# Row statistics moved to earlier places in VectorE's order, and more buffer slots in the last stage of a graph network with a routed FFN

**Profiler page.** The page is one execution under the profiler, slowest core; times in us unless marked ns, Lnnn a source line. Parts: engine busy times, 40 slices in busy tenths (PEclk is TensorE's granted clock), DMA queues, the critical chain, the costliest instruction groups (busy, mean ns, idle before and its releaser), DMA issues.

```text
span 438.7 us, 11187 instructions
## 1 busy us (share of the span) xinstructions
PE 348.4 (79%) x2285; PEld 280.7 (64%) x2285; DVE 294.9 (67%) x1458; ACT 228.6 (52%) x704; POOL 305.5 (70%) x339
## 2 busy tenths in 40 slices
PE   3889885877787766375889989889889898999991
PEld 2667774776676656254768777777777777844430
DVE  4587999999998996437557666766655555520664
ACT  2779886888799764311333343343343333422752
POOL 6534777677777777777767777777777757770665
PEclk9999999899999986559999999999999999999998
DMA  8823654444455564978766677777777777417984
GB/s 240 299 81 94 206 177 160 146 169 168 160 170 188 169 226 135 327 231 228 210 217 193 192 209 223 207 215 219 210 223 202 226 206 203 117 38 293 398 315 143
DMA packets 61683, 88.10 MB, mean 201 GB/s; under 512 B 10213, under 2 KB 40859, under 8 KB 61490
## 3 DMA queue, kind: packets, MB, share of 16 engines
q1 hardware_dynamic: 30786, 43.45, 33.5%
q0 software_dynamic: 10720, 25.32, 15.8%
q10 hardware_dynamic: 20112, 18.63, 14.2%
HBM read 55.61 MB, written 32.73 MB: 201 GB/s over the span
## 4 chain that ended last, share of the span: by engine, by line
DVE 25%; PE 25%; ACTq 18%; issue 12%; ACT 9%; DMA 3%; POOL 1%; DVEq 1%; POOLq 0%
PE psum L1395 6%; ACTq L659 6%; ACTq L313 5%; PE psum L1384 5%; ACTq L312 5%; ACT hid L664 4%; ACT xn L594 3%; PE psum L1435 2%; PE psum L1436 2%; DVE i L918 2%; DVE xmid L832 2%; PE psum L1297 2%; DVE st L846 2%; PE psum L1287 2%; DMA out_dram<-xrow 1%
## 5 line engine op out<-in xcount | busy, mean ns | idle before, releaser
L504 POOL DMA_INDIRECT token_y<-yb,xb x143 | 142.8, 998 | 48.3 <-issue 36.0
L478 POOL DMA_INDIRECT sorted_x<-xrow,rows x128 | 123.2, 962 | 43.4 <-issue 37.2
L664 ACT ACTIVATE hid<-psum,b_sb 128x256 f32<-128x256 f32 (+1 forms) x188 | 69.5, 420 | 129.3 <-PE psum L1395 59.6
L1395 PE MATMUL psum<-w_sb,hid 128*128 x572 | 85.5, 287 | 13.2 <-ACT hid L664 12.4
L1395 PEld LDWEIGHTS psum<-w_sb,hid 128*128 128x128 f32 x572 | 75.5, 194 | 24.6 <-issue 22.0
L1384 PE MATMUL psum<-xbT,w_sb 128*128 128x256 f32 (+1 forms) x376 | 83.5, 345 | 5.7 <-DVE xbT L1143 4.5
L1152 DVE TENSOR_TENSOR yb<-psum,b_bc 128x256 f32<-128x256 f32 (+1 forms) x94 | 33.9, 361 | 70.8 <-PE psum L1395 67.1
L1384 PEld LDWEIGHTS psum<-xbT,w_sb 128*128 128x128 f32 x376 | 57.8, 193 | 13.0 <-DVE xbT L1143 9.3
L1157 DVE SCALAR_TENSOR_TENSOR yb<-yb,xb 128x128 f32<-128x128 f32 x143 | 46.3, 352 | 3.3
L1279 PE MATMUL psum<-h_sb,att 128*128 128x129 f32 x256 | 35.9, 293 | 3.8 <-DVE att L786 3.8
L1374 PE MATMUL psum<-ident_aug,xb 128*128 128x128 f32 x143 | 33.1, 288 | 5.7 <-issue 4.4
(11 more groups left out here) (182 smaller groups left out, 572.0 us busy)
## 6 DMA issues: line engine op xcount, KB each, us to landing
xb<-sorted_x SPq DMA_DIRECT2D x49, 258.0 KB
w_sb<-w_dram ACTq DMA_DIRECT2D x94, 128.0 KB
adj_in<-adj_dram SPq DMA_DIRECT2D x32, 256.0 KB, 3.0
got<-token_y SPq DMA_DIRECT2D x16, 512.0 KB, 5.4
xb<-sorted_x SPq DMA_DIRECT2D x45, 129.0 KB
out_dram<-xrow ACTq DMA_DIRECT2D x16, 256.0 KB, 3.4
xmid<-x_dram SPq DMA_DIRECT2D x6, 512.0 KB, 7.6
token_y<-yb,xb POOLq DMA_INDIRECT x143
```

The source lines that it names most:

```text
L478: pool.indirect_dma_start(sorted_x, bass.IndirectOffsetOnAxis(ap=rows[:, slot, t, k:k + 1], axis=0), xrow[:, slot, k, t, :], None).then_in ...
L504: pool.indirect_dma_start(token_y, bass.IndirectOffsetOnAxis(ap=xb[:, q, t, TO:TO + 1].bitcast(I32), axis=0), yb[:, h, t, :], None, bounds ...
L664: last = act.activation(hid[:, u % RING, c, 0:n], psum[:, 2 + u % 2, c * BT:c * BT + n], ACT.Relu, bias=b1_sb[:, c, e])
L1395: last = mm(psum[:, 4 + u % 2, t * D:(t + 1) * D], hid[:, u % RING, c, t * P:(t + 1) * P], w2_sb[:, e, c * D:(c + 1) * D].rearrange("p a c ...
```

**Old kernel.**

| | before |
|---|---|
| median of three runs | 443.08 us (442.3 to 444.17) |
| profiled execution, its own time | 440.44 us |
| its span | 438.7 us |
| busy: PE, DVE, ACT, POOL | 348.4 (79%), 294.9 (67%), 228.6 (52%), 305.5 (70%) us |
| mean granted TensorE clock | 0.952 |
| GpSimd's 128 indirect DMAs to `sorted_x` | 39.74 to 203.7 us |
| GpSimd's 143 indirect DMAs to `token_y` | 203.97 to 394.8 us |
| the last stage's loads are issued from | 396.09 us |
| VectorE's wait for TensorE's transposes of the fourth pair's adj, ahead of 41.39 us | 2.14 us |

**Task.**

```python
def _layernorm(x, axis=-1, eps=1e-05):
    m = jnp.mean(x, axis=axis, keepdims=True)
    v = jnp.var(x, axis=axis, keepdims=True)
    return (x - m) / jnp.sqrt(v + eps)
...
# x (32, 256, 128), adj (32, 256, 256), nodemask (32, 256), all float32
# gnn, called with _layernorm(x):
h = jnp.einsum('bni,di->bnd', x, W) + b
logits = (h @ a1)[:, :, None] + (h @ a2)[:, None, :] + att_b
att = jax.nn.sigmoid(logits) * adj
att = att * mask[:, :, None] * mask[:, None, :]
att = att / (jnp.sum(att, axis=-1, keepdims=True) + 1e-08)
h_new = jnp.einsum('bij,bjd->bid', att, h) * mask[:, :, None]
x = x + h_new
# ffn, called with xn = _layernorm(x): 16 experts, the best 2 for each token
gate_logits = xn @ gate_w + gate_b
topk_vals, topk_idx = jax.lax.top_k(gate_logits, 2)
topk_w = jax.nn.softmax(topk_vals, axis=-1)
h = jax.nn.relu(jnp.einsum('bsh,ehf->bsef', xn, w1) + b1)
expert_out = jnp.einsum('bsef,efh->bseh', h, w2) + b2
sel = jnp.take_along_axis(expert_out, topk_idx[:, :, :, None], axis=2)
y = xn + jnp.sum(topk_w[..., None] * sel, axis=2)
x = x + (y - mean(y)) / jnp.sqrt(var(y) + EPS) * gamma + beta
```

**Patch.**

- VectorE takes chunk 4's statistics before `residual(0)` and chunk 5's before the first pair's experts are chosen; before, chunk 4's came after `variance(0)` and chunk 5's after turn 4. Chunks 6, 7, 8 follow turns 5, 6, 7.
- GpSimd forms the inverse deviations of six chunks in place of five, and VectorE those of the last three in one piece of 24 columns after turn 7, in place of two pieces of 16 after turns 5 and 9.
- In the first three pairs the attention products (`attend`) are woven into other places, and the second graph's stand by themselves; ScalarE normalises the second pair before it turns to `weigh(0)` and `norm1(4)`; TensorE transposes adj of pairs 1 and 3 after other work.
- In the last stage `z` has eight slots in place of four and `got` nine in place of six; the three new `got` slots lie in `adj_in`, `sig` and `att`, and `z` spreads over all three slots of `xrow`.

```diff
-GOT_RING = 6
+ZRING = 8
+GOT_OWN, GOT_RING = 6, 9
-POOL_X = 5
+POOL_X = 6
+LATE_X = len(XCHUNKS) - POOL_X
...
-        got = sb("got", [P, GOT_RING, GT, TOPK, D])
+        got = sb("got", [P, GOT_OWN, GT, TOPK, D])
+        got_late = [t[:, :, :, :].rearrange("p a t n -> p (a t n)").rearrange("p (g k c) -> p g k c", k=TOPK, c=D)
+                    for t in (adj_in, sig, att)]
...
-        z = xrow[:, 0, :, :, :].rearrange("p k t c -> p (k t c)")[:, 0:CRING * GT * D].rearrange(
+        z = xrow[:, :, :, :, :].rearrange("p s k t c -> p (s k t c)")[:, 0:ZRING * GT * D].rearrange(
...
+        def got_slot(g):
+
+            q = g % GOT_RING
+            return got[:, q, :, :, :] if q < GOT_OWN else got_late[q - GOT_OWN]
...
             for c in range(POOL_X - 1):
                 rstd1_of(c)
             rstd2_of(0)
+            rstd2_of(1)
             rstd1_of(POOL_X - 1)
-            rstd2_of(1)
...
             keep(0)
+            norm2(1)
+            weigh(0)
             norm1(4)
-            weigh(0)
-            norm2(1)
...
-            def rstd1_of(c):
-
-                lo, hi = XCHUNKS[c][0], XCHUNKS[c + 1][1]
-                dve.wait_ge(stats1, c + 2)
+            def rstd1_late_pairs():
+
+                lo, hi = XCHUNKS[POOL_X][0], XCHUNKS[-1][1]
+                dve.wait_ge(stats1, len(XCHUNKS))
...
             attend_all(0)
-            residual(0, graphs(1, 0))
-            variance(0, graphs(1, 1), True)
+            stats_of(4)
+            residual(0)
+            variance(0, graphs(1, 0), True)
+            for t in range(TPG):
+                attend(1, 1, t)
             setup_b2()
             setup_gate()
-            stats_of(4)
             residual(1, graphs(2, 0))
             variance(1, graphs(2, 1), True)
+            stats_of(5)
             choose(one_hot(which(0, largest(0))))
             place(0, pick(row_numbers(0)))
-            for m in range(3, PAIRS + 1):
+            residual(2)
+            r = variance(2, graphs(3, 0))
+            for t in range(TPG):
+                attend(3, 1, t)
+            norm_route_and_place(r, 1)
+            for m in range(4, PAIRS + 1):
                 turn(m)
-                if m in (4, 5):
+                if POOL_X <= m + 1 < len(XCHUNKS):
                     stats_of(m + 1)
-                if m == 5:
-                    rstd1_of(5)
-                if m in (7, 8):
-                    stats_of(m)
-                if m == 9:
-                    rstd1_of(7)
+                if m == len(XCHUNKS) - 2:
+                    rstd1_late_pairs()
...
-                if g >= CRING:
-                    dve.wait_ge(res_out[q], 16 * (g // CRING))
+                slot = g % ZRING
+                if g >= ZRING:
+                    dve.wait_ge(res_out[slot], 16 * (g // ZRING))
...
             aggregate(0, 0)
-            transpose_adj(1)
             project(1, 1, 1)
             transpose_x(2)
+            transpose_adj(1)
...
             project(3, 1, 1)
+            transpose_adj(3)
             transpose_x(4)
```

More of the change, by code:

```diff
@@ L188, in build @@
         newton = sb("newton", [P, 4, TPP])
-        var_eps1 = sb("var_eps1", [P, 2 * TPX])
-        bits1 = sb("bits1", [P, 2, 2 * TPX], I32)
-        newton1 = sb("newton1", [P, 4, 2 * TPX])
+        var_eps1 = sb("var_eps1", [P, LATE_X * TPX])
+        bits1 = sb("bits1", [P, 2, LATE_X * TPX], I32)
+        newton1 = sb("newton1", [P, 4, LATE_X * TPX])
         var2 = sb("var2", [P, 2, 2, TPP])
@@ L289, in build @@
             sem("summed"), sem("square_sums"), sem("std_done"), sem("z_done"), sem("res_done"))
-        res_out = [sem(f"res_out{q}") for q in range(CRING)]
+        res_out = [sem(f"res_out{q}") for q in range(ZRING)]
         pool_passed, dve_passed, sp_passed = sem("pool_passed"), sem("dve_passed"), sem("sp_passed")
@@ L404, in load_group @@
                     sp.wait_ge(summed, g - GOT_RING + 1)
-                sp.dma_start(got[:, q, :, :, :].rearrange("p (g t) k c -> p g (t k c)", t=TPG),
+                sp.dma_start(got_slot(g).rearrange("p (g t) k c -> p g (t k c)", t=TPG),
                              token_v[:, g * GT // TPG:(g + 1) * GT // TPG, :]).then_inc(got_in[q], 16)
@@ L409, in _ @@
                 load_group(g)
-            for q in range(CRING):
-                sp.wait_ge(res_out[q], 16 * GROUPS // CRING)
+            for q in range(ZRING):
+                sp.wait_ge(res_out[q], 16 * GROUPS // ZRING)
         @block.gpsimd
@@ L513, in finish @@
                 pool.wait_ge(z_done, i + 1)
-                tiles = z[:, i % CRING, :, :]
+                tiles = z[:, i % ZRING, :, :]
                 g.tensor_tensor(tiles, tiles, xmid[:, i * GT:(i + 1) * GT, :], ALU.add).then_inc(res_done, 1)
@@ L700, in store_group @@
             def store_group(g):
-                q = g % CRING
+                q = g % ZRING
                 act.wait_ge(res_done, g + 1)
@@ L1197, in scale @@
                 dve.wait_ge(dve_step, n)
-                if g >= CRING:
-                    dve.wait_ge(res_out[q], 16 * (g // CRING))
+                slot = g % ZRING
+                if g >= ZRING:
+                    dve.wait_ge(res_out[slot], 16 * (g // ZRING))
                 for t in range(GT):
-                    last = v.scalar_tensor_tensor(out=z[:, q, t, :], in0=psum[:, g % CBANKS, t * D:(t + 1) * D],
+                    last = v.scalar_tensor_tensor(out=z[:, slot, t, :], in0=psum[:, g % CBANKS, t * D:(t + 1) * D],
                                                   scalar=rs3[:, q, 1, t:t + 1], in1=gamma_bc[:, :], op0=ALU.mult, op1=ALU.mult)
@@ L1314, in turn @@
                     project(m + 1, 0, 1 - slot)
-                if valid(m):
+                if valid(m) and m > 3:
                     transpose_adj(m)
@@ L1434, in add_pair @@
                 y_v = psum[:, bank, :].rearrange("p (t c) -> p t c", c=D)
-                mm(y_v, ident[:, :], got[:, q, :, 0, :], start=True, stop=False)
-                mm(y_v, ident[:, :], got[:, q, :, 1, :], start=False, stop=True).then_inc(summed, 1)
+                mm(y_v, ident[:, :], got_slot(g)[:, :, 0, :], start=True, stop=False)
+                mm(y_v, ident[:, :], got_slot(g)[:, :, 1, :], start=False, stop=True).then_inc(summed, 1)
             def hold_clock(n):
```

**After the run.** Faster: a run takes 1.3% less time than it did.

The changed kernel took 436.61 us (median of four runs, 435.96 to 438.31) against 442.69 us of the kernel before on the same chips: ratio 0.9867, 95% interval 0.9825 to 0.9909, so 6.1 us faster. The prediction was 439.8 us with a range of 437.2 to 442.6: the direction was right, and the gain nearly twice the 3.3 us that was forecast.

The account below looks back on a forecast made before the run. The prediction took GpSimd's nearly gapless indirect DMAs from 40 to 395 us, then the last stage, as deciding. Scatters ending 1.0 us earlier plus 2.3 us from output slots made 3.3 us: 443.1 to 439.8 us, range 437.2 to 442.6.

Parts of the forecast that it names:

- The last stage: TensorE's 16 groups at the end: eight output slots remove VectorE's waits for stores, minus 2.3 us.
- the three more load slots: Last stage: nine load slots only start transfers sooner, since the sums never waited for loads after the first.
- The wait of GpSimd at 82.56 us: First stage: GpSimd's one noticeable wait for VectorE, 2.37 us, was expected to vanish, minus 2.1 us.
- the longer piece of inverse deviations: After turn 7 on VectorE: should about fit GpSimd's backlog; in the slower case it opens a 2.6 us gap.
- The start of GpSimd's stream: Chunk 5's statistics ahead of the first choice of experts were expected to start GpSimd's first DMA about 1 us later.
- scatters end about 1 us earlier: Net effect of the opening on GpSimd's stream, expected to reach the kernel's end because GpSimd stays nearly saturated: 1.0 us.
- What VectorE saves elsewhere in that stage buys nothing: First stage: GpSimd noticeably waits for VectorE only once, so VectorE's other savings there were given no gain.

**Why the prediction was too small.**

The main cause of the 6.1 us is two gains of about equal size. With the last stage's slots alone the kernel took 439.61 us against 442.44 (ratio 0.9941, 0.9923 to 0.9959), 2.6 us by the ratio; with the new opening alone it took 439.10 us (0.9938, 0.9904 to 0.9971), 2.7 us. The prediction had 2.3 us for the first and only 1.0 for the second. In a second set of runs the whole change took 436.90 us against 441.45 (0.9897, 0.9878 to 0.9917), 4.6 us less, which the range allowed (gains of 0.5 to 5.9 us): how far the number was off is less sure than which term was.

- **The last stage was sized right.** The prediction took VectorE's waits for stores, caused by four output slots, as what stretches TensorE's 16 groups from 27.5 to 29.85 us. With eight slots they take 27.48 us, and the change of slots alone is worth 2.6 us by its ratio. That the three more load slots give nothing also held as far as the runs can tell: with six in place of nine the whole change took 437.59 us (ratio 0.9898, against 0.9867 and 0.9897 with nine).
- **The wait of GpSimd at 82.56 us did vanish**, 2.1 us as forecast, and no wait of that size came back after the longer piece of inverse deviations: 0.76 us of idle time at 103.25 in the first trace of the change, nothing in the second.
- **The start of GpSimd's stream slipped by 2.0 us and not by 1**, which the prediction had set against those 2.1 us: the first indirect DMA starts at 41.72 us in place of 39.74. So the term "scatters end about 1 us earlier" was wrong in its own place: the first send to `token_y` starts at 204.46 us in the second trace of the change and at 203.97 before. Had the prediction's reason been the whole of it, the opening would have given nothing; that a gain of the forecast sign came from it was luck.
- **The step that failed is "What VectorE saves elsewhere in that stage buys nothing".** It was taken from GpSimd's row of nearly gapless DMAs. But the experts' results come from VectorE's chain through the same stage: after it come the last row numbers, the units' loads and their matmuls. With the new opening, which takes one chunk's statistics and one piece of inverse deviations out of that chain, the last row numbers come at 185.39 us in place of 188.41 (184.38 and 183.42 in two more traces), and the first unit's result at 194.51 in place of 197.32 (193.18, 192.51). Before, GpSimd finished its scatters on time and then waited four times between 212 and 230 us for results that weren't there, 1.94 us beyond its usual 0.30 each. In these three traces the four waits are gone, the result that GpSimd waits for around 350 us is ready 2.0 to 2.5 us earlier, and the way from the first send to the last takes 187.2 or 187.3 us in place of 189.8. That is 2.5 to 2.6 us, beside the opening's measured 2.7. The first trace of the change fits too: with a lower granted clock between 36 and 44 us (0.85 and 0.72) its chain was only 1.5 us ahead, two waits were there (1.0 us), and its last send came no earlier than before.
- **Shown by putting the time back.** About 4 us of extra statistics on VectorE, with results that nothing uses, late in the first stage where GpSimd had a backlog of more than 7 us, took the whole change from 436.90 to 440.04 us: the waits between 212 and 230 us came back with 2.1 us, those around 350 grew from 1.1 to 2.8, and in the traces the last send moved from 391.69 to 395.72 us. GpSimd's scatters did not wait for it.
- **Why the waits could be missed**: they were in the timeline of the kernel before, as four lines with 0.53 to 1.28 us of idle time among the first 107 sends, the others with 0.30 or 0.31, and each is small. The Trainium skill, Perfetto Trace Analysis, Optimization Strategy, says for a kernel with several regimes to find the gaps on the engine that is optimised for, within the regime, and what it waits for there. The traces here agree: 1.94 us of gaps right behind the change of stage, and all of them gone in the three traces with VectorE's chain 3.0 to 5.0 us shorter.

Not tried: which of the moved pieces gives how much of the shorter chain, the rewoven attention products and the other orders on ScalarE and TensorE included. In the second trace of the change pair 3's row numbers (counted from 0), with one chunk's statistics fewer in the turns before them, come at 66.37 in place of 68.16 us, 1.8 us earlier, and pair 8's, with a piece of inverse deviations fewer as well, at 118.08 in place of 121.88, 3.8 us. Why the first indirect DMA starts later was not tested either.

**What to carry to other kernels.**

When one engine looks saturated across two stages, look for its small waits just behind the border between them: they show what the next stage's first input is late for, and the engine that makes it is critical although the saturated one hardly waits for it in its own stage. A buffer that a store has to leave is worth more slots when the chain that ends last runs through such a store and the writer that waits for it; the load side of the same stage gained nothing that showed here, where the consumer did not wait for loads. And compare more than one trace of a kernel whose runs differ by 2 us before a difference of 2 us is put anywhere.

**What the runs showed of the hardware that was not expected.**

- In all seven traces GpSimd's first indirect DMA starts 2.4 to 2.7 us after the end of its last tensor operation, although its inputs were ready earlier by different amounts: in the kernel before at 39.74 us, 2.59 us of idle time with the row numbers ready at 38.77; in the changed one at 41.72, 2.48 us of idle time with them ready at 39.42. The last tensor operation before it ends 2.1 us later in the changed kernel (39.23 in place of 37.16 us), and the first DMA starts 2.0 us later. What happens in the time between them, and whether the one causes the other, no run here shows.
- The granted TensorE clock differed between executions of the same program: 0.85 and 0.72 on average in the stretches 36 to 40 and 40 to 44 us in one, 1.00 in another, of the two levels 1.2 and 2.4 GHz. In both TensorE had stood idle for 1.92 us ahead of 37.9 us. The eight transposes of adj behind it took 1.91 us in the one and 1.12 us in the other, and pair 1's row numbers came 1.4 us later. Why the clock was lower in one execution no run here shows.
- GpSimd's four waiting sends up to 230 us start 0.85 or 0.86 us after their `yb` (the experts' result that they send) is ready in the kernel before, but the 114th send starts 3.36 or 3.37 us after it in all seven traces. What takes the other 2.5 us no run here shows.
